# Graph convolution and segment maximum: four of eleven seeds to VectorE, all one-hot zones to ScalarE

### Which function is being tuned?

```python
# x (12500,16), 412500 edges sorted by dst, edge_attr (E,8), weight (E,1), D = 16
h = relu(layernorm(x))
for i in range(3):                                   # three convolutions
    W   = (edge_attr @ ew[i] + eb[i]).reshape(E, 16, 16)
    msg = einsum('ei,eio->eo', h[src], W)            # a 16x16 matrix for every edge
    h   = segment_sum(msg, dst) + h @ root_w[i] + root_b[i]
    h   = relu(batchnorm(h)) if i < 2 else relu(h)
x = x + h @ pred_w + pred_b
h = relu(layernorm(x))
h = segment_max(h[src] * weight, dst)                # the last stage
x = x + h @ W.T + b
```

### Which lines change?

In the convolutions, ScalarE makes all four zones (the comparison on VectorE, its constant and its semaphores go), VectorE seeds columns 4 to 7 with the operation that it has in the last stage, and ScalarE seeds the other seven. ScalarE's copy of the attribute factors to PSUM stands ahead of the passes instead of between them, and waits for VectorE's two products of the chunk before by a semaphore of their own. In the last stage the scan's flags are kept in PSUM (fp32) instead of SBUF (bf16).

```diff
+        pF = [pY[0][:, k, :] for k in range(SLOTS)]
...
+            dve_seeds = range(tp) if is_max else range(HEAD, HEAD + 4)
+            act_seeds = [j for j in range(tp) if j not in dve_seeds]
...
+            def flag_tile(s):
+                return pF[s][:, 0:D * T].rearrange("p (d t) -> p d t", t=T) if is_max else flags[s][:, :, :]
...
-            ACT_ZONES = ZONES if is_max else ZONES - 1
-            PER_ABS = 2 * ACT_ZONES - 1
+            PER_ABS = 2 * ZONES - 1
...
+            def hots(e, c1, c3, seeds):
+                s = slot(c3)
+                hots_gate(e, c1, c3)
+                abs_zone(e, s, 0, 0, tp, abs_done(c3, 0))
+                for j in seeds[0:1]:
+                    act_seed(e, later(c1, 1), j)
+                abs_zone(e, s, 1, 1, tp, abs_done(c3, 0))
+                for j in seeds[1:2]:
+                    act_seed(e, later(c1, 1), j)
+
+            def hots_rest(e, c3):
+                s = slot(c3)
+                relu_zone(e, s, 0, 0, tp, abs_done(c3, 1)).then_inc(s_abs.sem, 1)
+                relu_zone(e, s, 1, 1, tp, abs_done(c3, 2)).then_inc(s_abs.sem, 1)
+                abs_zone(e, s, 2, 0, tp, abs_done(c3, 3))
+                abs_zone(e, s, 3, 1, tp, abs_done(c3, 4))
+                relu_zone(e, s, 2, 0, tp, abs_done(c3, 5)).then_inc(s_abs.sem, 1)
+                relu_zone(e, s, 3, 1, tp, abs_done(c3, 6)).then_inc(s_hotk[s].sem, 1)
...
             def conv_body(...):
                 act_turn(e, c1, 0)
                 act_seed(e, c1, 8)
                 act_pe_factors(e, c1)
+                act_factors(e, c1)
                 act_seed(e, c1, 9)
                 act_flags(e, c1)
                 act_seed(e, c1, 10)
                 if more:
                     act_seed(e, c2, 0)
                     act_seed(e, c2, 1)
-                # abs 0, seed 2, abs 1, seed 3
+                if hot:
+                    hots(e, c1, c3, (2, 3))
                 act_turn(e, c1, 1)
                 if back:
                     act_store(e, later(c1, -1))
-                # relu 0, seed 4, factors, relu 1, seed 5, abs 2, seed 6, relu 2, seed 7
+                if hot:
+                    hots_rest(e, c3)
...
             # VectorE, body of a convolution's chunk c (c1, c2: the next two)
-                if again and not is_max:
-                    zone_compare(e, c2)
-                    next_picks(2)
+                if more and not is_max:
+                    dve_seed(e, c1, 5)
+                    pick(e, c1, 2)
+                    dve_seed(e, c1, 6)
...
-                    attrs(0, 8)
+                    attrs(0, 8).then_inc(s_attr_read.sem, 1)
                     next_picks(3)
-                    m_g = attrs(8, tg)
+                    if more:
+                        dve_seed(e, c1, 7)
+                    attrs(8, tg).then_inc(s_attr_read.sem, 1)
                     next_picks(4)
...
                 head_picks(0, 1)
+                if again and not is_max:
+                    dve_seed(e, c2, 4)
```

More of the change, by code:

```diff
@@ L135, in build @@
         zone_lane = sb("zone_lane", [P, ZONES])
-        last_zone = sb("last_zone", [P, 1])
         far_ramp = sb("far_ramp", [P, NEAR])
@@ L192, in build @@
         s_abs = sem("s_abs")
-        s_zone = slots(sem, "s_zone")
         s_primed = sem("s_primed")
-        s_seed = sem("s_seed")
+        s_act_seed = sem("s_act_seed")
+        s_dve_seed = sem("s_dve_seed")
         s_factors = sem("s_factors")
+        s_attr_read = sem("s_attr_read")
         s_pe_factors = sem("s_pe_factors")
@@ L228, in build @@
                  (real, io["real"]), (lin_w, io["lin_w"]), (gamma, io["gamma"]), (beta, io["beta"]),
-                 (edge_i, io["borders"]), (zone_lane, io["zone_lane"]), (last_zone, io["last_zone"]),
+                 (edge_i, io["borders"]), (zone_lane, io["zone_lane"]),
                  (far_ramp, io["far_ramp"]), (row_i, io["borders_row"]), (edge_w, io["edge_w"][0])]
@@ L610, in first_keys @@
             keyed = sem(f"s_keyed_{name}")
-            b_hotk, b_zone = [c.n for c in s_hotk], [c.n for c in s_zone]
+            b_hotk = [c.n for c in s_hotk]
             def load(n):
@@ L618, in sp @@
                             e.wait_ge(s_hotk[s].sem, b_hotk[s] + n)
-                    if b_zone[0]:
-                        for s in range(SLOTS):
-                            e.wait_ge(s_zone[s].sem, b_zone[s])
                     load_keys(e, keyed, n, tp)
@@ L653, in edges @@
             first, last = (0, turns, 0), (0, turns, CHUNKS - 1)
-            b_free, b_run, b_hotk, b_zone = ([c.n for c in cs] for cs in (s_free, s_run, s_hotk, s_zone))
+            b_free, b_run, b_hotk = ([c.n for c in cs] for cs in (s_free, s_run, s_hotk))
             b_rf = s_runfree.n
@@ L658, in edges @@
                 c.n for c in (s_gath, s_pick, s_xt, s_xeT, s_prod, s_abs))
-            b_fac, b_pefac, b_mul, b_seed = s_factors.n, s_pe_factors.n, s_multiplied.n, s_seed.n
+            b_fac, b_pefac, b_mul, b_read, b_act_seed, b_dve_seed = (
+                c.n for c in (s_factors, s_pe_factors, s_multiplied, s_attr_read, s_act_seed, s_dve_seed))
             primed = bump(s_primed)
@@ L677, in sp_body @@
                         gate(e, "sp", s_hotk[s], i + (b_hotk[s] + 2))
-                        if not is_max:
-                            gate(e, "sp", s_zone[s], i + (b_zone[s] + 1))
                     load_keys(e, keyed, i + 2, tp)
@@ L714, in pe_step @@
                 lanes_of = slice((TP_KEYS - tp + j) * P, (TP_KEYS - tp + j + 1) * P)
-                gate(e, "pe", s_seed, at(c, tp, b_seed + j + 1))
+                if j in act_seeds:
+                    gate(e, "pe", s_act_seed, at(c, len(act_seeds), b_act_seed + act_seeds.index(j) + 1))
+                else:
+                    gate(e, "pe", s_dve_seed, at(c, len(dve_seeds), b_dve_seed + dve_seeds.index(j) + 1))
                 for z in range(ZONES):
@@ L748, in pe_hots @@
                 gate(e, "pe", s_hotk[slot(c)], pair_at(c, 1, b_hotk[slot(c)] + 1))
-                if not is_max and c[2] >= SLOTS:
-                    gate(e, "pe", s_zone[slot(c)], pair_at(c, 1, b_zone[slot(c)]))
             def pe_body(e, c1, more):
@@ L793, in act_seed @@
                              bias=far_near[:, bass.ds(at(c, TP_KEYS, TP_KEYS - tp + j), 1)], scale=-1.0
-                             ).then_inc(s_seed.sem, 1)
+                             ).then_inc(s_act_seed.sem, 1)
             def act_turn(e, c, half):
@@ L818, in act_factors @@
                 else:
-                    gate(e, "act", s_multiplied, at(c, 2, b_mul))
+                    if c[2]:
+                        gate(e, "act", s_attr_read, at(c, 2, b_read))
                     e.copy(pA[:, 0:tg * EF], attr[s][:, 0:tg, :].rearrange("p t f -> p (t f)")
@@ L827, in act_flags @@
                 gate(e, "act", s_scan[s], pair_at(c, 1, b_scan[s]))
-                e.copy(flags[s][:, :, :], same[:, bass.ds(at(c, T, 0), T)].unsqueeze(1).to_broadcast([P, D, T])
+                e.copy(flag_tile(s), same[:, bass.ds(at(c, T, 0), T)].unsqueeze(1).to_broadcast([P, D, T])
                        ).then_inc(s_flags[s].sem, 1)
@@ L850, in abs_done, with conv_body @@
                 return at(later(c3, -SLOTS), PER_ABS, b_abs + k)
-            def conv_body(e, c1, back, more, hots):
+            def hots(e, c1, c3, seeds):
[15 more added lines that the diff above has]
+                relu_zone(e, s, 3, 1, tp, abs_done(c3, 6)).then_inc(s_hotk[s].sem, 1)
+            def conv_body(e, c1, back, more, hot):
                 c2, c3 = later(c1, 1), later(c1, 2)
-                s = slot(c3)
                 act_turn(e, c1, 0)
@@ L863, in conv_body @@
                     act_seed(e, c2, 1)
[L864 to L867, removed]
+                if hot:
+                    hots(e, c1, c3, (2, 3))
+                elif more:
                     act_seed(e, c2, 2)
-                if hots:
-                    abs_zone(e, s, 1, 1, tp, abs_done(c3, 0))
-                if more:
                     act_seed(e, c2, 3)
@@ L875, in conv_body, with max_body @@
                     act_store(e, later(c1, -1))
[L876 to L894, removed]
+                if hot:
+                    hots_rest(e, c3)
+            def max_body(e, c1, back, more, hot):
                 c3 = later(c1, 2)
-                s = slot(c3)
                 act_factors(e, c1)
@@ L900, in max_body @@
                     act_store(e, later(c1, -1))
[L901 to L910, removed]
+                if hot:
+                    hots(e, c1, c3, ())
+                    hots_rest(e, c3)
             act_body = max_body if is_max else conv_body
@@ L917, in act @@
                     e.wait_ge(s_primed.sem, primed)
-                    for j in range(8):
+                    for j in range(HEAD):
                         act_seed(e, first, j)
@@ L940, in dve_seed @@
                                 far_near[:, bass.ds(at(c, TP_KEYS, TP_KEYS - tp + j), 1)], FAR,
```

(45 more changed lines are left out.)

### Where does the old version spend its time?

The page is one execution under the profiler, slowest core; times in us unless marked ns, Lnnn a source line. Parts: engine busy times, 40 slices in busy tenths (PEclk is TensorE's granted clock), DMA queues, the critical chain, the costliest instruction groups (busy, mean ns, idle before and its releaser), DMA issues.

```text
span 16375.8 us, 184344 instructions
## 1 busy us (share of the span) xinstructions
PE 11538.3 (70%) x48810; PEld 10054.2 (61%) x48810; DVE 8333.4 (51%) x12741; ACT 7641.2 (47%) x10147; POOL 7584.3 (46%) x7908
## 2 busy tenths in 40 slices
PE   4777777777277777777747777777775677777775
PEld 3666666666266666666646666666664567666674
DVE  4555555555345555555545555555554455555553
ACT  2555545554145555544534554555553444444442
POOL 5444444444544444444444444444444444444445
PEclk7888888888688888888878888888887888888887
DMA  2111111111111111111112111111111110010010
GB/s 71 57 55 57 56 55 57 55 57 55 44 56 56 57 55 57 57 55 57 55 41 68 56 58 55 57 56 57 56 57 41 23 28 25 25 28 25 25 28 18
DMA packets 438326, 799.98 MB, mean 49 GB/s; under 512 B 161005, under 2 KB 258446, under 8 KB 437721
## 3 DMA queue, kind: packets, MB, share of 16 engines
q0 software_dynamic: 252928, 435.66, 10.8%
q1 hardware_dynamic: 185048, 361.26, 6.3%
HBM read 667.06 MB, written 129.31 MB: 49 GB/s over the span
## 4 chain that ended last, share of the span: by engine, by line
PE 41%; another core or an unknown queue 24%; issue 14%; ACT 10%; DVE 5%; ACTq 2%; POOL 2%; SPq 0%; DVEq 0%; DMA 0%; POOLq 0%
PE pY L719 37%; ACT pY L791 4%; PE pY L742 4%; ACT apart L600 3%; POOL gathered L526 2%; ACT hot_key L606 2%; DVE xe L931 1%; DVE hot_key L250 1%; ACTq L215 1%; DVE pY L938 1%; ACTq L791 1%; DVE gathered L250 1%; ACTq L217 1%; PE pY L443 0%
## 5 line engine op out<-in xcount | busy, mean ns | idle before, releaser
L719 PE MATMUL pY<-part,hot_key 128*128 128x400 f32 x44640 | 10143.5, 388 | 2107.7 <-ACT pY L791 839.8
L719 PEld LDWEIGHTS pY<-part,hot_key 128*128 128x128 f32 x44640 | 9264.9, 216 | 2979.0 <-ACT pY L791 1414.2
L526 POOL DMA_INDIRECT gathered<-conv_table,idx x5580 | 5315.8, 953 | 6600.6 <-DVE idx L1097 4860.1
L931 DVE TENSOR_REDUCE xe<-pY 128x16 f32<-128x400 f32 x5580 | 3153.9, 571 | 7033.0 <-remote 3476.8
L600 ACT ACTIVATE apart<-key_pair,zone_lane 128x1408 f16<-128x1408 f16 (+1 forms) x1618 | 2387.9, 1491 | 4639.2 <-remote 3171.0
L526 POOL DMA_INDIRECT gathered<-max_table,idx x1736 | 1692.5, 975 | 1802.7 <-DVE idx L1097 1233.5
L791 ACT ACTIVATE pY<-far_ramp,far_near 128x400 f32<-128x400 f32 x4092 | 2364.6, 584 | 342.7 <-issue 283.8
L606 ACT ACTIVATE hot_key<-apart 128x1408 fp32r<-128x1408 f16 (+1 forms) x1618 | 2245.0, 1403 | 0.0
L742 PE MATMUL pY<-edge_w,xeT 96*128 96x432 f32 (+2 forms) x2976 | 1392.6, 597 | 864.7 <-ACT xeT L801 807.8
L1046 DVE TENSOR_REDUCE msg<-gathered 128x240 f32<-128x2160 f32 x744 | 1558.5, 2095 | 0.2
L801 ACT COPY xeT<-pT 80x128 f32<-80x128 f32 x744 | 194.8, 262 | 2746.8 <-remote 1753.1
(11 more groups left out here) (126 smaller groups left out, 1597.9 us busy)
## 6 DMA issues: line engine op xcount, KB each, us to landing
key_pair<-key_rows SPq DMA_DIRECT2D x186, 704.0 KB
scanned<-run_pair SPq DMA_DIRECT2D x248, 416.0 KB, 2.4
gathered<-conv_table,idx POOLq DMA_INDIRECT x5580
key_pair<-key_rows SPq DMA_DIRECT2D x62, 768.0 KB
attr_pair<-in_attr SPq DMA_DIRECT2D x186, 208.0 KB
gathered<-max_table,idx POOLq DMA_INDIRECT x1736
conv_table<-gathered SPq DMA_DIRECT2D x24, 504.0 KB, 3.1
conv_table<-rows SPq DMA_DIRECT2D x18, 504.0 KB, 3.2
```

The source lines that it names most:

```text
L526: e.indirect_dma_start(out=G[s][:, t, 0:width], out_offset=None, in_=table[:, :], in_offset=bass.IndirectOffsetOnAxis(ap=idx[s][:, t:t + 1 ...
L719: ins = e.matmul(bank_of(c, j), hot_key[s][:, z, lanes_of], part[:, z * NEAR:(z + 1) * NEAR, :], start=False, stop=(z == ZONES - 1 and k = ...
L931: e.tensor_reduce(xe[slot(c)][:, j * D:(j + 1) * D], bank_of(c, j).rearrange("p (r d) -> p d r", d=D), AX.X, ALU.min).then_inc(s_pick.sem, 1)
```

### How long did it take before?

| what | before |
|---|---|
| time, median of 3 | 16401.25 us (16400.78 to 16401.93) |
| profiled execution, its time / its span | 16377.55 us / 16375.8 us |
| busy: PE, DVE, ACT, POOL | 70%, 51%, 47%, 46% of the span |
| mean granted TensorE clock | 0.835 of full speed |
| seed of a bank on ScalarE, x4092 | 584 ns each |
| pick (minimum) on VectorE, x5580 | 571 ns each |
| chunks in a stretch of 2000 us of a convolution | 63 |

### What happened to the run time?

Run time went up by 1.6%.

The changed kernel takes 16665.49 us (median of 8, 16653.38 to 16679.99) where the kernel before takes 16404.55 (median of 8): a ratio of 1.0157, 95% interval 1.0146 to 1.0168. It is slower by 261 us.

A forecast was written before the change was run, and what follows sets the result against it. It took a ring over TensorE, VectorE and ScalarE to bound the convolutions: 0.6 us a chunk saved over 372 chunks, 220 us, nothing for the last stage, giving 16,180 us (range 15,850 to 16,520).

The forecast's parts named there:

- For the last stage I count nothing: Last stage: it keeps its seeds and its flags change only their place, so no gain or loss was counted.
- The chunk is a ring with no engine full: Convolutions: each chunk is a ring over TensorE, VectorE and ScalarE; TensorE's column matmuls idle 2.2 us a chunk awaiting ScalarE's seeds.
- two waits of 0.39 us: Convolutions, columns 4 to 7: TensorE's waits for seeds between ScalarE's passes go, 0.8 us a chunk, of which 0.6 counted.
- 0.9 us more on VectorE: Convolutions: VectorE loses a 1.62 us comparison, gains four seeds of 0.63 us; its later waits can take up the extra.
- ScalarE's block just fits: Convolutions: ScalarE's passes in one block, 8.4 us, end near 6517.1, before the following copy is wanted near 6517.4.
- the way to slower that I named: Convolutions: ScalarE's block ends about 0.5 us behind the old copy, delaying first product and column 8; about 16,550 us.
- the clock as a width: TensorE's clock, granted at half speed in part of each chunk, can widen either result; no size given.

### Why was the prediction wrong?

The main cause: the last stage's scan flags in PSUM. That part alone, put into the kernel before, made it 209 us slower in a second set of runs (ratio 1.0116, 1.0085 to 1.0147), and in the two traces of the change, from the first runs, the last stage grew by 209.0 us of 300.9.

**"For the last stage I count nothing: the flags change only their place."** This step failed: it put at nothing a term that measured 209 us and carries most of the loss. The scan itself did not change (1.01 us either way). With flags and messages both in SBUF, 88 of the 124 scans lengthened one of GpSimd's gathers, up to 1.66 us instead of 0.94; with the flags in PSUM no gather was lengthened. The Trainium skill has a rule that fits, in "SBUF — State Buffer", section "SBUF: two separate sides": VectorE and GpSimd share a pair of SBUF ports, an exclusive lock, which a VectorE instruction with two SBUF inputs contends for with a GpSimd one that reads SBUF; whichever starts first has it for the whole instruction. The trace agrees for gathers that begin inside a scan (all 118 end 0.7 to 0.9 us behind it), but not the other way round: the 59 scans that begin inside a gather are no slower, 1.01 to 1.04 us. What the longer gather was good for is argued from one more run: with the flags in PSUM, a break of 0.94 us made by hand at the same place, ahead of the fifth gather of each burst (GpSimd's gathers of a chunk, issued back to back), shortened the last stage by 565 us.

**"The chunk is a ring with no engine full, and part of TensorE's waits for ScalarE's seeds goes."** The waits did shrink: 1087 to 906 us of idle time ahead of the columns' matmuls, about 0.5 us a chunk where I counted 0.8, as two waits of 0.39 us. That 0.39 us was read from a weight load; the matmuls of columns 4 to 7 in that chunk ran on with gaps of 0.07 us at most, in one row of 32 (second line below):

```profile
6507.20 1.06 DVE L931 TENSOR_REDUCE xe<-pY 128x16 f32<-128x400 f32 x2 [8.60 <-PE pY L719]
...
6510.52 7.37 PE L719 MATMUL pY<-part,hot_key 128*128 128x400 f32 x32
```

But these waits were not on the path. While GpSimd issues a burst of gathers, 17 to 19 us of a chunk of 28 to 32, TensorE's results reach the other engines late from about 5 us on, by up to 14 us behind their recorded end; many come only when the burst is over. Halving the gathers of the last stage shortened it from 3584.0 to 2631.5 us. The rows before showed it: VectorE's longest waits were for TensorE or "remote", long after the group in question had its recorded end: 8.60 us in the first line above, with an end at 6494.6. I read the recorded ends as the times at which results are there. The Trainium skill warns of that in "Perfetto Trace Analysis", section "Tensor Engine Instruction (MATMUL, LD_WEIGHTS)": the end of a matmul is estimated, and its semaphore goes out only when PSUM has acknowledged the bytes. The trace agrees in that the signals come later than the ends, by 9.0 us in the case read in the last stage.

**"0.9 us more on VectorE is taken up by its waits further on."** Only in part. All four seeds stand ahead of the indices that start the next burst. The time from the first pick behind a burst to the next burst grew from 10.57 to 10.91 us in the median, and VectorE was busy for 10.55 of it instead of 9.71, so little was left to take up more. That this time is on the path is shown in the second set of runs: in the changed kernel with the flags back in SBUF, moving one pick of 0.57 us from ahead of the indices to behind them saved 407.6 us.

**"ScalarE's block just fits."** Right in most chunks: in the chunk read it ends at 6525.6 us and the copy at 6527.91 waits for TensorE, and in 289 of 366 chunks the copy waits on past the block's end. So the way to slower that I named, a block that ends late, is not the main one, and 16,550 us would have been near for a wrong reason. Yet the move of the zones has a price: with all zones on ScalarE and the four seeds left there too, the convolutions took 161 us more than those of the change (one trace each, in a third set of runs, where the change's convolutions take the same as in the first, 11777.7 and 11782.0 us). Against the kernel before (11702.7 in the first set) zones and early factors together would cost about 236 us, of which the seeds on VectorE give 161 back: an estimate across two sets of runs. The zones alone were not run.

**The range** of 15,850 to 16,520 us lay below 16,665. I left the clock as a width; in the last stage it went down, to 0.816 from 0.865.

What stays open: why the results are held. No run tells whether the gathers' issue, their descriptors or their data do it, only that their number and a break among them move it. And the convolutions' part varies from set to set: 79 us by the traces of the first, 351 us (2.0%) timed in the second, on a chip where it would outweigh the flags.

### What carries over to other kernels?

Pair the consumer's start with the producer's recorded end, and look at what else runs where the two come apart; a wait put down to "remote" or to an engine recorded idle is the place to look. Before an operand is moved out of another engine's way, ask what the other engine will do faster and who lives on its breaks: here moving the flags, which left the bursts of gathers undisturbed, cost 209 us. Where a burst sets the rhythm, the work to shorten is what stands ahead of its start, whatever the engines' busy shares.

### What did the runs show of the hardware that was not expected?

TensorE's signals are late inside long bursts of GpSimd's indirect gathers, not at once but from about 5 us on; those that are held to the end come mostly 1 to 3 us behind the last gather (median 2.8 us in the second convolution). A break of 0.94 us after the fourth gather keeps them timely for about four gathers more. A scan with two inputs in SBUF makes a gather that begins early inside it end about 0.8 us behind the scan; with a gather already under way neither is slowed. TensorE's clock went down in the hold that was read: three stretches of the changed kernel, with the last matmul ahead of them ended by the record at 14033.5 and the signal coming at 14037.6. The granted clock falls to 0.50 (1.2 of 2.4 GHz) while TensorE stands idle, and is still there when work comes back:

```profile
14034.00:14036.00 2.00, 0.00 (x0) 0.00 (x0) 0.00 (x0) 0.00 (x0) 1.39 (x3) 1.00 0.05 4
14036.00:14038.00 2.00, 0.00 (x0) 0.00 (x0) 0.37 (x1) 0.00 (x0) 0.58 (x1) 0.54 0.09 8
14038.00:14040.00 2.00, 1.20 (x4) 1.19 (x5) 1.62 (x4) 1.98 (x2) 0.00 (x0) 0.50 0.00 0
```

The same kernel before took 16404.55, 16793.86 and 16422.91 us in the three sets of runs, the second of them on another chip than the third.
